# Ternary FFN: the up half leaves PSUM through ScalarE and is multiplied in by GpSimd

### Which function is being tuned?

```python
def _act_quant(x):
    scale = 127.0 / jnp.clip(jnp.max(jnp.abs(x), axis=-1, keepdims=True), 1e-05)
    xq = jnp.clip(jnp.round(x * scale), -128.0, 127.0) / scale
    return x + jax.lax.stop_gradient(xq - x)

def _bitlinear(x, w):
    return jnp.einsum('bsi,oi->bso', _act_quant(x), _weight_quant(w))
gate = jax.nn.silu(_bitlinear(x, w_gate))      # (4, 1024, 1024)
up = _bitlinear(x, w_up)                       # (4, 1024, 1024)
return _bitlinear(gate * up, w_down)           # (4, 1024, 256)
```

### What was edited?

The step `b_up` moves from VectorE to two engines. ScalarE copies the up bank with its scale into a new buffer `b_upx` of 512-column halves and frees the bank. GpSimd multiplies that buffer into the gated half in place and signals `b_gated`, and `b_quant` waits for this signal. ScalarE waits, before it writes a half of `b_upx`, until GpSimd has used that half of the tile before.

```diff
@@ EMPTIED_BY_ACT
-    "b_T", "b_hT", "f_T", "f_hT"))
+    "b_T", "b_up", "b_hT", "f_T", "f_hT"))
@@ vector_program
-            def b_up(b, t, half):
-                bank = bank_of("b_up", b, t, half)
-                cols = slice(half * HALF, (half + 1) * HALF)
-                go.wait_ge(*full("b_up", b, t, half))
-                go.wait_ge(*empty("b_gate", b, t, half))
-                go.wait_ge(b_scales_made, nth["b_norm", b, t] + 1)
-                e.scalar_tensor_tensor(b_hid[:, t % 2, cols], bank[:, :], b_sc[:, t % 4, 3:4], b_hid[:, t % 2, cols],
-                                       ALU.mult, ALU.mult).then_inc(vector_emptied, 1)
-
             def b_quant(b, t):
                 si = b_sc[:, t % 4]
-                go.wait_ge(*empty("b_up", b, t, 0))
-                go.wait_ge(*empty("b_up", b, t, 1))
+                go.wait_ge(b_gated, nth["b_up", b, t, 1] + 1)
@@ scalar_program
+            def b_up(b, t, half):
+                bank = bank_of("b_up", b, t, half)
+                number = nth["b_up", b, t, half]
+                go.wait_ge(*full("b_up", b, t, half))
+                if number >= 2:
+                    go.wait_ge(b_gated, number - 1)
+                e.activation(b_upx[:, half * HALF:(half + 1) * HALF], bank[:, :], ACT.Copy,
+                             scale=b_sc[:, t % 4, 3:4]).then_inc(scalar_emptied, 1)
@@ gpsimd_program
+            def b_up(b, t, half):
+                cols = slice(half * HALF, (half + 1) * HALF)
+                go.wait_ge(*empty("b_gate", b, t, half))
+                go.wait_ge(*empty("b_up", b, t, half))
+                e.tensor_tensor(b_hid[:, t % 2, cols], b_hid[:, t % 2, cols], b_upx[:, cols], ALU.mult).then_inc(b_gated, 1)
```

More of the change, by code:

```diff
@@ L580, in build @@
         tern_raw, tern_tmp, tern_bf, tern_s = carve(([3, TERN], F32), ([TERN], F32), ([TERN], BF16), ([8], F32))
-        b_xqf, b_xq, b_xT, b_sig, b_hid, b_gu, b_dn, b_hq, b_hT, b_sc = carve(
+        b_xqf, b_xq, b_xT, b_sig, b_hid, b_gu, b_dn, b_hq, b_hT, b_sc, b_upx = carve(
             ([C], F32), ([2, C], BF16), ([2, CC, P], BF16), ([FF0], F32), ([2, FF0], F32), ([2, CC, FF0], BF16),
-            ([FF0 // P, C], BF16), ([2, FF0], BF16), ([FF0 // P, P], BF16), ([4, 8], F32))
+            ([FF0 // P, C], BF16), ([2, FF0], BF16), ([FF0 // P, P], BF16), ([4, 8], F32), ([FF0], F32))
         w4_raw, w4_q, w4_t1, w4_t2, w4_amax, w4_T = carve(
@@ L625, in build @@
             sem("b_xq_made"), sem("b_scales_made"), sem("b_tanh_made"), sem("b_hq_made"))
+        b_gated = sem("b_gated")
         w4_here, w4_stored = [sem(f"w4_here{i}") for i in range(2)], [sem(f"w4_stored{i}") for i in range(2)]
@@ L1662, in vector_program @@
                   "x_score": x_score, "x_scale": x_scale, "x_out": x_out, "b_begin": b_begin, "b_norm": b_norm,
-                  "b_gate": b_gate, "b_up": b_up, "b_quant": b_quant, "b_down": b_down, "fp4w_load": fp4w_load,
+                  "b_gate": b_gate, "b_quant": b_quant, "b_down": b_down, "fp4w_load": fp4w_load,
                   "fp4w_scale": fp4w_scale, "fp4w_round": fp4w_round, "f_begin": f_begin, "f_norm": f_norm,
@@ L1933, in scalar_program @@
                   "fp4w_T": fp4w_T, "x_T": x_T, "x_exp": x_exp, "x_pT": x_pT, "b_T": b_T, "b_gate": b_gate,
-                  "b_hT": b_hT_, "f_T": f_T, "f_gate": f_gate, "f_hT": f_hT_})
+                  "b_up": b_up, "b_hT": b_hT_, "f_T": f_T, "f_gate": f_gate, "f_hT": f_hT_})
         def gpsimd_program(e):
@@ L2080, in gpsimd_program @@
             walk({"cut": cut, "v_decayed": v_decayed_, "square": square, "fold_begin": fold_begin, "x_begin": x_begin,
-                  "x_norm": x_norm, "x_scale": x_scale, "b_begin": b_begin, "fp4w_scale": fp4w_scale,
+                  "x_norm": x_norm, "x_scale": x_scale, "b_begin": b_begin, "b_up": b_up, "fp4w_scale": fp4w_scale,
                   "fp4w_round": fp4w_round, "f_begin": f_begin, "f_norm": f_norm, "f_round": f_round,
```

### What did one profiled run look like?

One profiled execution on the slowest core, in us unless ns is written; L12 is line 12 of the kernel. 1 busy time (PEld: TensorE's weight loads), 2 busy tenths in 40 slices (PEclk: granted clock), 3 DMA queues, 4 the chain that ended last, 5 costly groups with the idle time before them and its releaser, 6 DMA issues. The chain is left out here.

```text
span 2931.5 us, 42556 instructions
## 1 busy us (share of the span) xinstructions
PE 2352.7 (80%) x15457; PEld 1369.7 (47%) x15518; DVE 1935.4 (66%) x4962; ACT 1441.2 (49%) x3177; POOL 737.3 (25%) x1088
## 2 busy tenths in 40 slices
PE   4897879877798777688879877887987698879767
PEld 2443435534455433344445444544555355546545
DVE  2754577677476788666856578666755676577567
ACT  2455434434434343344555566645854566657411
POOL 0010012100022002220024332444434344446323
PEclk8898889979899897899889889888999899989889
DMA  6344321112402112311211221121121221220000
GB/s 170 71 114 95 91 82 34 35 45 49 134 22 46 46 22 61 88 31 45 47 37 35 51 51 27 40 63 35 32 50 36 62 45 40 44 54 8 27 30 15
DMA packets 95374, 154.69 MB, mean 53 GB/s; under 512 B 12062, under 2 KB 79782, under 8 KB 88542
## 3 DMA queue, kind: packets, MB, share of 16 engines
q1 hardware_dynamic: 87358, 120.85, 18.2%
q0 software_dynamic: 7808, 31.13, 3.5%
HBM read 102.92 MB, written 49.02 MB: 52 GB/s over the span
## 5 line engine op out<-in xcount | busy, mean ns | idle before, releaser
L1740 ACT ACTIVATE prob<-bank 128x512 f32<-128x512 f32 (+3 forms) x768 | 344.3, 499 | 356.2 <-PE bank L853 179.8
L1779 ACT ACTIVATE prob<-prob 128x512 f32<-128x512 f32 (+3 forms) x768 | 369.2, 525 | 111.0 <-DVE prob L1346 109.4
L1291 DVE CUSTOM_DVE_ANT_0 bank<-bank,mask_qk 128x128 f32<-128x128 f32 (+3 forms) x512 | 245.4, 505 | 153.3 <-PE bank L834 152.3
L1985 POOL TENSOR_TENSOR prob<-prob,Y 128x128 f32<-128x128 f32 x512 | 241.6, 493 | 260.0 <-ACT prob L1779 258.5
L834 PE MATMUL bank<-SK,SQ 102*128 102x512 bf16 (+3 forms) x768 | 228.0, 358 | 89.7 <-issue 25.4
L850 PE MATMUL bank<-SQ,SK 105*128 105x512 bf16 (+3 forms) x768 | 245.3, 353 | 51.6 <-DMA SQ<-max_dram 13.2
L1038 PE MATMUL bank<-arena 128*128 128x385 f32 (+2 forms) x640 | 252.6, 522 | 31.0 <-DMA arena<-VO_dram 25.9
L1066 PE MATMUL bank<-arena 128*128 128x256 f32 (+1 forms) x960 | 258.1, 396 | 2.9 <-ACT arena L1867 2.9
L1346 DVE TENSOR_SCALAR prob<-bank 128x512 int32<-128x512 int32 (+3 forms) x384 | 201.7, 548 | 59.8 <-PE bank L918 58.5
L918 PE MATMUL bank<-SQ,SK 96*128 96x512 bf16 (+3 forms) x768 | 205.3, 345 | 40.6 <-DVE prob L1346 34.9
L1674 ACT ACTIVATE arena<-bank 128x256 f32<-128x256 f32 (+5 forms) x260 | 132.5, 513 | 186.6 <-PE bank L773 62.4
(11 more groups left out here) (206 smaller groups left out, 4508.2 us busy)
## 6 DMA issues: line engine op xcount, KB each, us to landing
qk_dram<-qk_parts SPq DMA_DIRECT2D x128, 192.0 KB, 2.8
SQ<-qk_dram SPq DMA_DIRECT2D x32, 384.0 KB
SK<-qk_dram SPq DMA_DIRECT2D x32, 384.0 KB
SQ<-qk_dram SPq DMA_DIRECT2D x32, 256.0 KB
SK<-qk_dram SPq DMA_DIRECT2D x32, 256.0 KB
A_dram<-arena SPq DMA_DIRECT2D x48, 154.0 KB
VO_dram<-arena SPq DMA_DIRECT2D x48, 154.0 KB
arena<-fp_gu_dram POOLq DMA_DIRECT2D x4, 1408.0 KB, 6.5
```

What stands on the lines that cost most here:

```text
L1291: masked = e.tensor_tensor_reduce(bank[:, 0:width], bank[:, 0:width], mask_qk[:, HALF - width:HALF], 1.0, NEG, ALU.add, ALU.max, to)
L1740: e.activation(prob[number % NPROB][:, 0:width], bank[:, 0:width], ACT.Exp).then_inc(scalar_emptied, 1)
L1779: e.activation(pr, pr, ACT.Square, bias=EPS_POW / 2, scale=0.5).then_inc(squared, 1)
L1985: e.tensor_tensor(pr[:, 0:P], pr[:, 0:P], decays[h][:, k * P:(k + 1) * P], ALU.mult).then_inc(diag_decayed, 1)
```

### How long did it take before?

| | |
|---|---|
| median of 3 runs | 2924.71 us (2922.68 to 2928.16) |
| the profiled execution's own time | 2932.81 us |
| its span | 2931.5 us |
| granted TensorE clock, mean | 0.897 of full |
| PE busy | 2352.7 us (80%) |
| DVE busy | 1935.4 us (66%) |
| ACT busy | 1441.2 us (49%) |
| POOL busy | 737.3 us (25%) |

### What was predicted before the run?

VectorE was taken to set the pace where the change acts. 32 tiles x 0.8 us is 25 us, of which about half, some 12 us, reaches the end: 2912 us, within 2893 to 2932.

### What happened to the run time?

Change in run time: +0.52%.

The change makes the kernel slower: 2941.98 us median (2934.86 to 2947.76, 15 runs) against 2926.59 us (2921.12 to 2937.21, 15 runs). The ratio is 1.0052, with a 95% interval of 1.0040 to 1.0064, so some 15 us are lost. The profiled execution has a span of 2937.9 us and a mean granted clock of 0.898, against 0.897 before.

The account below looks back on a forecast made before the run.

Parts of the forecast that it names:

- VectorE sets the pace where the change acts: First batch's ternary FFN: VectorE was busy 56.55 of 60 us, TensorE 44.54, ScalarE 23.75, GpSimd not at all.
- VectorE loses about 42 us of work: Up product: 64 operations of 748 ns leave VectorE; at 0.66 us each that is 42 us of its time.
- Attention work fills the wait, so that a tile gains 0.8 us in the mean: Ternary FFN tiles: attention work between the halves lets nearly 1.3 us return; mean 0.8, over 32 tiles 25 us.
- about half of VectorE's gain reach the end: Kernel's end: TensorE, busy 74% of the stretch, has limits of its own, so some 12 us of 25 arrive.
- The chain of one tile was to take 3.1 us from the first gating to the reduction: One FFN tile: gating 0.7, two GpSimd products 2.2, two handovers of 0.1 each; 3.1 us, no gain.
- The product would take 1.06 to 1.15 us: GpSimd's 512-column product, priced between its 256-wide product of 621 ns and its 704-wide one of 1386 ns.
- The way to the other side: Before the reduction: late up half, VectorE waits for copy plus product; 32 x 0.4 us net, 2938 us; slower 0.22.
- The rival that fell: Queue theory, set up after the result, no chance given: ScalarE's 64 further copies delay the tanh and the attention's exponentials.

### Why was the prediction wrong?

**The outcome and its cause.** The forecast was 2912 us, 12 us faster than the kernel before; the kernel takes 2941.98 us, 15 us slower (ratio 1.0052, 1.0040 to 1.0064). The main cause is that VectorE now stands 53.9 us before the reductions that open the quantising, where it stood 0.7 us, until GpSimd's product of the tile's second half is done. That is more than the 42.9 us of work that it was rid of. With only the first half of each tile moved, the stall is 2.3 us and the kernel is faster than before (0.9976, 0.9963 to 0.9989). With only the second half moved, the same amount of work, the stall is 43.2 us and the kernel is slower (1.0037, 1.0020 to 1.0055).

**VectorE sets the pace where the change acts: held.** In a stretch of 60 us of the first batch's ternary FFN it was busy 56.55 us before the change. When the product was cut to half its width, 19.7 us less idle time before the reduction made the kernel 0.63%, some 18 us, faster.

**VectorE loses about 42 us of work: held.** Its busy time fell by 42.9 us.

**Attention work fills the wait, so that a tile gains 0.8 us in the mean: this step failed.** The prediction let "nearly the whole 1.3 us" of a tile come back wherever attention work of VectorE stands between the halves. But such work helps only if it stands behind the last gating, between it and the reduction, and there is mostly too little: in 13 of the 32 tiles VectorE has no operation there, and over all 32 only 24 us of them. So 31 of the 32 reductions wait for GpSimd, 1.7 us each in the mean. The term of 32 x 0.8 = 25 us gained was, in VectorE's account of the traces, 16.5 us lost: 42.9 us of work saved, 53.2 us more idle time before the reduction, 14.5 us more before the gating, 8.3 us less before the up product and the down half. The prediction then let about half of VectorE's gain reach the end, for TensorE's limits. Here nearly all of the 19.7 us of wait that the half-wide product saved reached it, but with the first half alone moved 21.3 us less work gave only some 7, since 15.6 us of it went into a longer wait for the tanh.

**The chain of one tile was to take 3.1 us from the first gating to the reduction, "no gain at all": it was 4.49 us, a loss.** The prediction strung gating, two products of GpSimd and two handovers together and left out the second half's copy on ScalarE. In that tile the second product waited 1.15 us, not for the first product but for that copy, which ran from 668.42 to 669.11 us after matmuls that ended at 668.38. Over the whole kernel 24 of the 64 products waited last for the copy, 18 of them those of a second half. Seven second products followed directly on the first, as the prediction had it, and there too the reduction waited 1.4 to 2.0 us. Some of that tile's delay is the clock and not the change: the same two matmuls took 1.06 us at a granted clock of 0.50 (its 1.2 GHz level), and 0.60 us before at 1.00.

**The product would take 1.06 to 1.15 us: it took 1.27 us.** The prices were taken from GpSimd's products whose second operand is one scale for each block of 16 elements (621 ns at 256 columns, 1386 at 704). A product of two full operands is dearer than those: 726 ns at 256 columns and 1271 ns at 512, which is 545 ns for 256 columns or 2.13 ns each. The trace before had a row of that kind, the sum of two full operands in the cross attention:

```profile
L2011 POOL TENSOR_TENSOR X<-X,arena 128x256 f32<-128x256 f32 x64 | 46.2, 728 | 82.8 <-DMA arena<-VO_dram 52.9 <-DVE xn_b L1203 29.9
```

Its 728 ns at 256 columns would have shown that 621 ns was too low. Over 32 tiles the misjudged 0.12 to 0.21 us of one product is an estimated 4 to 7 us, less than the 12 us that were forecast, so this alone doesn't turn the sign. The Trainium skill, GPSIMD Engine Reference, section 3.1, puts a two-input operation at about 2.6 cycles an element at 1.2 GHz, an estimate of 2.17 ns; the trace agrees. The opening of that page of the Trainium skill says that VectorE is roughly twice as fast at ordinary elementwise work. Here the same product out of the same buffer took 693 ns on VectorE, 1.83 times faster.

**The way to the other side was named, and priced at 2938 us.** The prediction said that VectorE might stand before the reduction for copy plus product, 0.69 + 1.15 us instead of 0.75, with 0.4 us net a tile. The wait came about, and the size was near (15 us lost against 13), but it was given as the less likely case, with 0.22 for slower. It was also to come from a late up half, which fits the 18 second products that waited last for the copy and not the seven that followed on the first. And it was to reach the end by way of the masks and maxima that TensorE waits for. The traces don't show that: from the first FFN to the end of the fourth, the waits of TensorE's attention matmuls for row maxima came to 24.4 us before and 23.1 after, and those for the gating to 14.1 and 21.3.

**The rival that fell.** ScalarE's further copies might have delayed the tanh, since VectorE's wait for it rose from 12.3 to 26.8 us. With all 64 copies kept on ScalarE and the product back on VectorE that wait was 12.9 us, and with the first half alone moved it was 27.9 us in a kernel that is faster than before. It grows because VectorE arrives earlier. The copies do cost something by their own place in the chain: copies on ScalarE with the product on VectorE made the kernel 0.32% slower (1.0017 to 1.0046).

**What stays open.** The loss is uneven. At the end of the FFN the trace is 0.6 us behind that of before in the first batch, 2.4 ahead in the second, 2.0 behind in the third and 13.7 behind in the fourth. The fourth runs beside the second layer's attention: in its stretch of the kernel before (1731 to 1826 us) GpSimd is busy 24.1 us, against at most 1.2 in each of the other three. Its eight reductions wait 18.7 us, but those of the third wait 16.0 for a smaller loss. The granted clock in that stretch was also lower, 0.87 after against 0.92 before, and one pair of traces differs by 7 us behind the FFN, where the kernels are the same. So the traces don't tell how much of that batch's loss comes from GpSimd's queue, from late copies or from the clock, and no run separated them. How the stall divides between copy, handovers and product is known only in part: 256 columns less of each product took 19.7 of its 53.9 us away. Nor do the runs give the copies' share of the 15 us: the 64 copies with the product kept on VectorE lost 9 us, but without the stall and without the work saved. Nor is it shown why quantising six steps later costs 25 us in the kernel before, beyond the waits that it makes (TensorE 13.0 us for the quantised tile, VectorE 41.8 us for the down half).

### What carries over to other kernels?

Before work is moved off the busiest engine, follow the result back to that engine: if it waits for it as its very next step, its order being fixed, it pays for all of the new chain (copy, handovers, the slower engine's product) that no other work of its own covers, and the busy time saved is only the other side of the account. Move the part whose result is needed last: half of this change, the first half of each tile, hides under the second and gains 0.24%, while the other half loses 0.37%. And price an operation on GpSimd by a row with the same kinds of operands, not only the same width.

### What did the runs show of the hardware?

- A product of two full float32 operands on GpSimd took 726 ns at 128x256 and 1271 ns at 128x512, while one with a scale for each block of 16 as its second operand took 621 ns at 128x256 and 1386 ns at 128x704. A repeated operand was not cheaper in every case: the product with one scale for each head took 964 ns at 128x308 and 1786 ns at 128x616. Why isn't shown.
- In one tile the handovers between engines were short: 0.14 us from the end of ScalarE's copy to the start of GpSimd's product (669.11 to 669.25), and 0.03 us from the end of the product to VectorE's reduction (670.52 to 670.55).
- GpSimd's 64 products all took between 1262 and 1282 ns beside VectorE's work, and VectorE's gating took 684 ns in the mean, against 683 before: no stretching of one by the other shows.
